# Node values made image by image in the convolution block, and the last mixture's experts moved into the edge loop

## The chip, the cores and the metric

The kernel runs on one core of a Trainium2 chip. The metric is the device time of one execution in microseconds (us). The core's engines are TensorE (PE in the rows; its weight loads are PEld), VectorE (DVE), ScalarE (ACT), GpSimd (POOL, which here issues the gathers) and SyncE (SP, which issues the plain transfers). They run their own instruction lists in order and meet at semaphores.

## The reference, cut to what matters

The network works on 8 images of 32 x 32 pixels with 64 channels, so on N = 8192 tokens. Four blocks follow one another, each added to its input: a channel attention, a mixture of 16 experts, a 3 x 3 convolution with weights of +1 and -1 behind a normalization, and a graph attention that picks two of four experts for each token:

```
h = (x @ W_gat).reshape(N, 4 heads, 4 experts)          # node values
e = leaky_relu(a_src[src] + a_dst[dst], 0.2)            # one score per edge and head
alpha = softmax of e over the edges of each dst
agg = segment_sum(h[src] * alpha, dst) + b_gat          # then a layer norm, a mean over heads, top 2 of 4
hh = gelu(x @ W1[ei] + b1[ei])                          # four experts on every token
out = out + g[:, None] * (hh @ W2[ei] + b2[ei])
```

The edge list has 262144 random pairs. Edges with a target outside 0..8191 drop out, and sources above 8191 are clamped to the last node. The four experts of the last lines don't need the edges: their outputs (`eo`) are weighted only at the end, in the stage called route.

## The kernel before

Stages follow one another, each in a block whose end all engines await. The stages that the change touches:

**convolve** (L1183). The mixture's outputs come from DRAM in 16 transfers that SP issues, then SP issues the convolution's weights (`cw`) and the rest. VectorE makes signs of the weights, adds the outputs of all images to the stream (`add_outs`, L1280), and goes through the images: `before(b)` normalizes and cuts the rows into three bf16 parts kept as float32 (`split_rows`, L395 to L398), TensorE turns them (L1342), ScalarE lays them into padded rows (L1311), TensorE convolves (L1351), and `behind(b)` adds the result, normalizes again and cuts (the tokens end in `stacks`, L1317). Behind the last image stand the cutting of the last weights and the count of edges per block of nodes (L1119 to L1144), which gives the number of turns of the edge loop.

**publish** (L1377). TensorE makes the node values of all tokens (L1446), VectorE the rows of the table that the edges gather from (L1416 to L1431), SP stores it. In the same block the four experts run for 16 groups of 512 tokens: hidden products L1475, Gelu L1504, output products L1455, back-turning L1463, and the bias L1436.

**edges** (L1525). Edges are sorted by target. One of 64 lanes holds a block of 128 target nodes; a turn takes 128 edges of each lane, so the loop has 9 turns here, and each turn has four groups of 16 lanes. GpSimd gathers one row per edge (L283: 16 gathers for a group, 64 in a turn, and one more for the next turn's keys). The gathers for the next turn start at three points of a turn: when group 2 has placed the sources (L1688), when group 3 has stepped the keys (L1716), and when group 3 has used its rows (L1804). Within a group the work is one chain between engines: TensorE turns the scores (L1892), VectorE scans them for the highest per node (L1773), TensorE turns back (L1894), VectorE cuts into parts, TensorE finds the highest (L1898, 48 small products), VectorE makes the one-hot rows of the next group (L1721, 128x2048, against node numbers in PSUM), TensorE turns these (L1854) and ScalarE copies them (L1821), VectorE cuts again, TensorE spreads it over the edges (L1905), VectorE takes the gap (L1793), ScalarE the exponential (L1837), VectorE weights the rows (L1801) and cuts them, and TensorE sums them (L1916). Beside the chain stand the next group's products (L1862, L1865, L1870), and the count of clamped edges: 64 further lanes share them, one-hot rows of node (128x2048) and of block (128x1024), multiplied in L1877.

In **route** VectorE is busy nearly all the time; the change doesn't touch it.

## Time and profile before

| | us |
|---|---|
| median of 3 runs | 2436.7 (2434.63 to 2437.78) |
| the profiled execution | 2433.66, of which its span is 2431.9 |
| convolve, from the end of the mixture to 908.4 | 211.4 |
| publish up to its experts | 15.6 |
| publish's experts | 138.5 |
| edges: the way to the first group, 1062.5 to 1171 | 108.5 |
| edges: eight turns, 1171 to 2254 | 1083.0 |
| edges: the ninth turn, in which nothing is gathered | 58.0 |
| route | 120.0 |

All stretches are counted from the span's start. Over the span TensorE is busy for 969.5 us (40%), VectorE for 1407.8 (58%), ScalarE for 481.0 (20%) and GpSimd for 901.5 (37%): no engine is the bound of the whole, so every stage has to be read by itself, and in the edge loop, where the chain goes from engine to engine, a busy share says little and the wait that ends last says what counts.

### The profile page before, as it was taken

Reading aid. Unit: us, or ns where it says so; the run is one execution under the profiler, and the core shown is the slowest. Engines: PE = TensorE matmul, PEld = TensorE weight load, DVE = VectorE, ACT = ScalarE, POOL = GpSimd, SP = SyncE. Lnnn points to the kernel's source line nnn. Section 1 sums busy time; section 2 is a strip of 40 time slices with the busy share of each in tenths; the row PEclk is TensorE's granted clock in tenths of the full one; section 3 lists DMA queues with packets and bytes.
Section 4 is the critical chain, followed back from the end, with each engine's and each line's share of the span. In section 5 each row is a group of like instructions: output and inputs, shape, how many; then the busy total and the mean of one; then the engine's idle time right before and its main releaser. Section 6 shows DMA issues by size and latency. Waiting matters only on the chain. (4 is left out here: it accounts for less than half of the span.)

```text
span 2431.9 us, 38312 instructions
## 1 busy us (share of the span) xinstructions
PE 969.5 (40%) x13313; PEld 746.3 (31%) x13313; DVE 1407.8 (58%) x2955; ACT 481.0 (20%) x957; POOL 901.5 (37%) x889
## 2 busy tenths in 40 slices
PE   1323225888835548940424242241414242331600
PEld 1222114666625542220323132231413131231500
DVE  7998998998848872120525344251625353351888
ACT  1222213454413324420101010000100010000111
POOL 0364644665520000036253535436263525345000
PEclk8555556666657769975555555555555555555555
DMA  5000001111150001001000000001000000000000
GB/s 113 14 23 19 24 28 36 43 40 40 39 108 1 35 1 18 0 6 10 5 8 6 9 6 8 8 7 10 5 9 6 9 6 9 7 8 8 2 14 22
DMA packets 113591, 46.59 MB, mean 19 GB/s; under 512 B 92503, under 2 KB 108591, under 8 KB 112802
## 3 DMA queue, kind: packets, MB, share of 16 engines
q0 software_dynamic: 27712, 20.51, 5.1%
q1 hardware_dynamic: 83666, 21.85, 4.8%
q10 hardware_dynamic: 2064, 2.10, 0.4%
q8 instruction: 111, 1.82, 0.3%
q14 instruction: 38, 0.31, 0.0%
HBM read 28.98 MB, written 15.89 MB: 18 GB/s over the span
## 5 line engine op out<-in xcount | busy, mean ns | idle before, releaser
L283 POOL DMA_INDIRECT edges_rows<-table,edges_src x576 | 545.4, 947 | 507.2 <-DVEq L1689 272.0
L183 DVE TENSOR_TENSOR sorting_keys<-sorting_keys 128x1024 f32<-128x1024 f32 (+1 forms) x392 | 372.3, 991 | 19.6 <-ACT sorting_keys L264 15.1
L1821 ACT ACTIVATE edges_hotT<-edges_hot_ps 128x1024 bf16<-128x1024 bf16 x74 | 72.6, 1022 | 929.6 <-remote 583.1
L1905 PE MATMUL edges_chain<-edges_now_parts,edges_hotT 128*128 128x4 bf16 x1728 | 74.2, 166 | 418.9 <-issue 411.0
L675 POOL DMA_INDIRECT y_rows<-mixture_yt,mixture_xin x143 | 181.4, 1268 | 132.4 <-ACT mixture_yt L890 73.9
L670 POOL DMA_INDIRECT x_rows<-mixture_sent,mixture_slot x128 | 159.0, 1243 | 156.0 <-DVE mixture_slot L732 117.5
L1905 PEld LDWEIGHTS edges_chain<-edges_now_parts,edges_hotT 128*128 128x128 bf16 x1728 | 61.7, 104 | 440.7 <-issue 440.3
L1793 DVE SCALAR_TENSOR_TENSOR edges_gap<-edges_chain,edges_score 128x64 f32<-128x64 f32 x36 | 7.9, 219 | 273.1 <-PE edges_chain L1905 273.1
L994 PE MATMUL mixture_bank<-mixture_xT,sorting_w_part 128*128 128x128 bf16 x858 | 119.5, 263 | 45.1 <-DVE mixture_hidden L817 24.8
L994 PEld LDWEIGHTS mixture_bank<-mixture_xT,sorting_w_part 128*128 x858 | 86.7, 108 | 81.0 <-issue 72.8
L1752 DVE TENSOR_TENSOR all_sums<-all_sums,edges_chain 128x320 f32<-128x320 f32 x36 | 17.6, 488 | 158.1 <-DMA mixture_xin<-x_rows 111.3
L1342 PE MATMUL convolve_turned<-all_ident,convolve_parts 128*128 128x128 f32 x256 | 52.0, 388 | 115.1 <-DVE convolve_parts L398 115.1
L1783 DVE TENSOR_TENSOR edges_found<-edges_chain,edges_none 128x64 f32<-128x64 f32 x36 | 8.1, 225 | 154.2 <-remote 142.6
L1854 PE MATMUL edges_hot_ps<-edges_ident,edges_hot 128*128 128x128 bf16 x592 | 72.6, 307 | 44.5 <-issue 23.6
L1643 POOL IOTA edges_part_i<- 128x64 int32 x1 | 0.2, 181 | 238.3 <-SPq L1534 238.3
L1436 DVE TENSOR_TENSOR all_eo<-publish_back,publish_ub 128x1024 f32 x16 | 19.6, 1225 | 118.7 <-PE publish_back L1463 118.7
L1721 DVE TENSOR_TENSOR edges_hot<-edges_node_ps,edges_local 128x2048 bf16<-128x2048 f32 x37 | 84.5, 2283 | 0.0
L1721 DVE TENSOR_TENSOR edges_hot_last<-edges_node_ps,edges_last_n 128x2048 bf16<-128x2048 f32 x37 | 84.5, 2283 | 0.0
L1342 PEld LDWEIGHTS convolve_turned<-all_ident,convolve_parts 128*128 128x128 f32 x256 | 47.0, 207 | 117.9 <-issue 117.9
L1916 PE MATMUL edges_chain<-edges_term_parts,edges_hot 128*128 128x20 bf16 x1728 | 53.0, 179 | 59.5 <-DVE edges_term_parts L1639 56.4
L1854 PEld LDWEIGHTS edges_hot_ps<-edges_ident,edges_hot 128*128 128x128 bf16 x592 | 59.4, 140 | 49.5 <-issue 49.1
L1898 PE MATMUL edges_chain<-edges_end_parts,edges_hot 128*128 128x4 bf16 x1728 | 52.1, 166 | 56.1 <-DVE edges_end_parts L1639 43.0
(380 smaller groups left out, 2511.0 us busy)
## 6 DMA issues: line engine op xcount, KB each, us to landing
edges_rows<-table,edges_src POOLq DMA_INDIRECT x576
mixture_xin<-x_rows SPq DMA_DIRECT2D x143, 49.0 KB
all_eo<-y_rows SPq DMA_DIRECT2D x16, 256.0 KB, 4.0
y_rows<-mixture_yt,mixture_xin POOLq DMA_INDIRECT x143
sorting_w<-in_L_ffn_w_dram SPq DMA_DIRECT2D x4, 512.0 KB, 8.5
x_rows<-mixture_sent,mixture_slot POOLq DMA_INDIRECT x128
out_dram<-all_x_sb SPq DMA_DIRECT2D x8, 256.0 KB
constants_src_i<-in_L_ffn_edge_index_dram SPq DMA_DIRECT2D x1, 1024.0 KB, 4.9
```

The lines of the kernel that those rows point to most:

```text
L183: self.st.mark(dve.tensor_tensor(target[half], source[0], source[1], (ALU.min, ALU.max)[half]))
L283: pool.indirect_dma_start(to, None, rows, where).then_inc(done, 16)
L670: pool.indirect_dma_start(x_rows, bass.IndirectOffsetOnAxis(ap=slot[g % 2][:, c, t:t + 1], axis=0), now[c][:, t, :], None).then_inc(scatte ...
L675: pool.indirect_dma_start(y_rows, bass.IndirectOffsetOnAxis(ap=xin[j % XB][:, ROWX - 2:ROWX - 1].bitcast(U32), axis=0), yt[j % YB][:, :], ...
L994: ins = pe.matmul(h_ps[j % 2][:, m * P:(m + 1) * P], ws[m][n][:, bass.ds(experts[j], H)], xT[j % 2][:, (n // 2) * P:(n // 2 + 1) * P], sta ...
L1342: ins = pe.transpose(turned[n][:, t * P:(t + 1) * P], stacked, ident[:, :])
L1721: return dve.tensor_tensor(to[:, :, :].rearrange("p t (n two) -> p t n two", two=2), numbers[:, 0:n].rearrange("p (n two) -> p n two", two ...
L1821: act.activation(hotT[g % 2][:, half * width:(half + 1) * width], hot_ps[half][:, :].bitcast(BF16), ACT.Copy)\
L1854: ins = pe.transpose(hot_ps[half][:, :].bitcast(BF16)[:, t * P:(t + 1) * P], hot[g][:, half * (GB // 2) + t, :], ident16[:, :])
L1898: ins = pe.matmul(found_ps[:, t * HEADS:(t + 1) * HEADS], hot[g][:, t, :], end_parts[:, n, t * HEADS:(t + 1) * HEADS], start=(n == 0), sto ...
L1905: ins = pe.matmul(now_ps[:, t * HEADS:(t + 1) * HEADS], hotT[g % 2][:, t * P:(t + 1) * P], now_parts[:, n, t * HEADS:(t + 1) * HEADS], sta ...
L1916: ins = pe.matmul(sum_ps[:, t * Q:(t + 1) * Q], hot[g][:, t, :], term_parts[:, n, t * Q:(t + 1) * Q], start=(n == 0), stop=(n == 2))
```

## The change

Three things are changed.

One: `images` takes the place of `convolve` and of publish's first part. Its loop is unrolled, the parts stay bf16 (two casts fewer per cut, turning in bf16), an image's outputs are added just ahead of its use, the node products of an image (L1408 of after) follow its turning, and node values are made for images 0 to 3, 4 to 6 and 7, each stored by itself.

Two: publish is gone. The experts run in the edge loop, in its first eight turns, one image per turn and a quarter of it (256 tokens) per group. There are now at least nine turns (there were nine before), and the loop is written twice: eight turns with experts, the rest without.

Three: clamped edges are counted in the lane of their own block. One-hot rows for them have 64 columns, for pairs of nodes; a factor of two columns (`odd16`) splits the pair. The products go to the bank that the flags use, are copied with them, and VectorE adds them up. Node numbers for the one-hot rows are bf16 in SBUF now, and one bank of PSUM takes both halves of the turned rows.

```diff
-def split_rows(dve, st, y, rough, parts, ready):
+def split_rows(dve, st, y, parts, ready):
     for n in (1, 0):
-        st.link(dve.tensor_copy(rough[:, :, :], y[:, :, :]))
-        st.mark(dve.tensor_copy(parts[:, :, n, :], rough[:, :, :]))
-        st.link(dve.tensor_tensor(y[:, :, :], y[:, :, :], rough[:, :, :], ALU.subtract))
+        st.link(dve.tensor_copy(parts[:, :, n, :], y[:, :, :]))
+        st.link(dve.tensor_tensor(y[:, :, :], y[:, :, :], parts[:, :, n, :], ALU.subtract))
...
             for b in range(B):
                 for c in range(2):
...
+                if b == 0:
+                    for half in range(2):
+                        sp.dma_start(cw[half * C:(half + 1) * C, :].rearrange("c (a d) -> c a d", d=C),
...
+            add_outs(0)
+            before(0)
+            dve.wait_ge(loaded, 64)
...
+                if b + 2 < B:
+                    add_outs(b + 2)
+                if b == 2:
+                    starts.find_lanes(dve)
+                if b == 4:
+                    starts.count_inside(dve)
+                if b == 5:
+                    nodes(0)
+                    starts.most_turns(dve, turns_ps)
+            nodes(1)
+            nodes(2)
...
-                    if g == LAST - 1:
-                        dve.wait_ge(keys_turned, k + 2)
-                        place_sources(st, slice(0, LAST * GB), src_ready[0])
...
+                    st.link(dve.tensor_tensor(counts[:, tiles(g), :], counts[:, tiles(g), :],
+                                              fresh[g % 2][:, 2 * P:].rearrange("p (t two) -> p t two", two=2), ALU.add))
+                    if g == LAST - 1:
+                        dve.wait_ge(keys_turned, k + 2)
+                        place_sources(st, slice(0, LAST * GB), src_ready[0])
...
+                    one_hot_last(nxt)
                     dve.wait_ge(ends_turned, at(g))
                     split(dve, st, end_parts, end_ps, left[:, :], end_parts_ready)
                     one_hot(nxt)
...
-                    one_hot_last(st, nxt)
+                    dve.wait_ge(decay_ready, at(g))
+                    by_head = sums[:, tiles(g), :].rearrange("p t (h k) -> p t h k", h=HEADS)
+                    st.mark(dve.tensor_tensor(by_head, by_head,
+                                              decay[:, :, :].unsqueeze(3).to_broadcast([P, GB, HEADS, NE + 1]), ALU.mult))
                     dve.wait_ge(now_ready, at(g))
...
                     if g > 0:
                         add_sums(g - 1)
+                        if with_outs:
+                            add_bias(g - 1)
...
+            def hide(k, g):
+                act.wait_ge(hidden_ready, k * GROUPS + (g + 1))
+                for e in range(K):
+                    act.activation(hidden[:, e, :], hidden_ps[:, e * QT * P:(e + 1) * QT * P], ACT.Gelu, bias=ub1[:, e:e + 1])\
+                        .then_inc(hidden_made, 1)
...
+            def hidden_products(k, g):
+                tokens = [s[:, bass.ds(k * (TB * P) + g * QT * P, QT * P)] for s in stacks]
+                for e in range(K):
+                    for m in range(3):
+                        ins = pe.matmul(hidden_ps[:, e * QT * P:(e + 1) * QT * P], us[m][:, e * H:(e + 1) * H], tokens[m // 2],
+                                        start=(m == 0), stop=(m == 2))
+                ins.then_inc(hidden_ready, 1)
+
+            def out_products(nth):
+                wait_apart(pe, hidden_made, nth * K + K, spare)
+                for t in range(QT):
+                    for e in range(K):
+                        ins = pe.matmul(out_ps[:, (t * K + e) * C:(t * K + e + 1) * C], hidden[:, e, t * P:(t + 1) * P],
+                                        u2[:, e, :], start=True, stop=True)
+                ins.then_inc(outs_ready, 1)
...
-                    turn_hot(nth + 1, nxt)
+                    turn_hot(nth + 1, nxt, 0)
                     wait_apart(pe, now_parts_ready, nth + 1, spare)
...
                     ins.then_inc(now_ready, 1)
+                    turn_hot(nth + 1, nxt, 1)
+                    if with_outs:
+                        hidden_products(k, g)
                     spread_ad(nth + 1, nxt)
...
                     ins.then_inc(sum_ready, 1)
+                    if with_outs:
+                        wait_apart(pe, biased, nth + 1, spare)
+                        out_products(nth)
```

Three places show what moved. The first is TensorE's list in one group of the edge loop, before the change, from the turned scores to the next group's turned scores (`edges_hot` are one-hot rows, `edges_hotT` the same turned).

```order
L1892 MATMUL edges_side<-all_ident,edges_score 64x128
L1894 MATMUL edges_chain<-all_ident,edges_ends 128x64
L1898 MATMUL edges_chain<-edges_end_parts,edges_hot 128x4 x48
L70 ISA
L1854 MATMUL edges_hot_ps<-edges_ident,edges_hot 128x128 x16
L1905 MATMUL edges_chain<-edges_now_parts,edges_hotT 128x4 x48
L70 ISA
L1862 MATMUL edges_side<-edges_ad_parts,edges_hotT 128x4 x48
L1865 MATMUL edges_side<-edges_one,edges_hot 128x1 x16
L1870 MATMUL edges_spread_ps<-edges_flags,edges_spread_far 64x128
L1870 MATMUL edges_spread_ps<-edges_flags,edges_spread 64x128
L1877 MATMUL edges_times_ps<-edges_hot_block,edges_hot_last 128x64 x16
```

Behind these rows stand only the sum (L1916) and the next group's L1892. The second place is the same list after the change, from the spreading products (L1876 is the old L1905) to the next group's turned scores.

```order
L1876 MATMUL edges_chain<-edges_now_parts,edges_hotT 128x4 x48
L70 ISA
L1810 MATMUL edges_hot_ps<-edges_ident,edges_hot 128x128 x8
L1838 ISA
L1838 MATMUL edges_hidden_ps<-graph_stack,graph_u_part 128x256 x2
L1838 REGISTER_ALU
L1838 MATMUL edges_hidden_ps<-graph_stack,graph_u_part 128x256 x10
L70 ISA
L1818 MATMUL edges_side<-edges_ad_parts,edges_hotT 128x4 x48
```

```order
L1889 MATMUL edges_chain<-edges_term_parts,edges_hot 128x20 x48
L70 ISA
L1846 MATMUL edges_out_ps<-graph_u,edges_hidden 128x64 x8
L1863 MATMUL edges_side<-all_ident,edges_score 64x128
L1865 MATMUL edges_chain<-all_ident,edges_ends 128x64
```

Half of the turning now stands behind the spreading products, twelve hidden products stand ahead of the next group's products, and eight output products stand between the sum and the next group's scores. The third place is ScalarE's list in one group, after the change (L1756 copies turned one-hot rows, L1765 and L1767 are the two exponentials, L1761 copies the flags, L1772 is the Gelu).

```order
L1756 ACTIVATE edges_hotT<-edges_hot_ps 128x1024
L1765 ACT_TABLE_LOAD
L1765 ACTIVATE edges_decay<-edges_fall 128x64
L1767 ACTIVATE edges_weight<-edges_gap 128x64
L1760 REGISTER_ALU
L1761 ACTIVATE edges_fresh<-edges_spread_ps 64x288
L1772 ACT_TABLE_LOAD
L1772 ACTIVATE edges_hidden<-edges_hidden_ps,graph_ub 128x256 x4
```

Before the change the list had no table load within a group, and no Gelu: the same rows read copy, copy, decay, weight, flags.

## Rows read from the trace of the kernel before

**Rows 1.** Windows: two stages, busy time by engine, granted clock, DMA share, GB/s.
```profile
924.00:1062.50 138.50, 122.46 (x429) 38.53 (x427) 19.69 (x17) 57.11 (x76) 0.00 (x0) 1.00 0.07 5
1171.00:2254.00 1083.00, 345.17 (x7820) 294.08 (x7818) 440.93 (x1137) 95.42 (x168) 492.54 (x520) 0.50 0.07 7
```

**Rows 2.** Timeline, start of convolve (start, duration, idle before, what ended it).
```profile
697.63 15.33 SPq L1232 DMA_DIRECT2D all_eo<-y_rows  x16
...
717.64 0.46 DVE L1245 TENSOR_SCALAR convolve_cw<-convolve_cw 128x576 f32<-128x576 f32 x1 [29.01 <-DMA convolve_cw<-in_L_conv_kernel_dram]
...
730.70 0.43 DVE L396 CAST convolve_parts<-convolve_rough 128x512 f32<-128x512 bf16 x1
...
733.62 10.12 DVE L1280 TENSOR_TENSOR all_x_sb<-all_x_sb,all_eo 128x512 f32<-128x512 f32 x14
734.14 3.64 PE L1342 MATMUL convolve_turned<-all_ident,convolve_parts 128*128 128x128 f32 x16 [44.68 <-DVE convolve_parts L398]
...
752.27 0.69 DVE L1262 TENSOR_TENSOR all_x_sb<-all_x_sb,convolve_conv 128x512 f32 x1 [0.16 <-DVE convolve_parts L398]
```

**Rows 3.** Timeline, end of convolve and start of edges.
```profile
885.42 0.69 DVE L1262 TENSOR_TENSOR all_x_sb<-all_x_sb,convolve_conv 128x512 f32<-128x512 f32 x1 [8.52 <-PE convolve_conv L1351]
...
897.96 1.29 DVE L1119 TENSOR_SCALAR convolve_less<-convolve_lane_rows,convolve_field_i 128x2048 bf16<-128x2048 f32 x1
...
1062.70 0.18 POOL L1643 IOTA edges_part_i<- 128x64 int32 x1 [238.34 <-SPq L1534]
```

**Rows 4.** Timeline, one group of the edge loop with no gather beside it.
```profile
1310.99 0.42 PE L1892 MATMUL edges_side<-all_ident,edges_score 128*64 128x128 f32 x1
...
1316.34 1.86 PE L1854 MATMUL edges_hot_ps<-edges_ident,edges_hot 128*128 128x128 bf16 x16 [0.78 <-DVE edges_hot L1721]
...
1317.38 1.94 ACT L1821 ACTIVATE edges_hotT<-edges_hot_ps 128x1024 bf16<-128x1024 bf16 x2 [10.58 <-PE edges_hot_ps L1854]
...
1318.15 2.29 DVE L1721 TENSOR_TENSOR edges_hot_last<-edges_node_ps,edges_last_n 128x2048 bf16<-128x2048 f32 x1
1318.28 1.42 PE L1905 MATMUL edges_chain<-edges_now_parts,edges_hotT 128*128 128x4 bf16 x48
...
1321.48 0.22 DVE L1793 SCALAR_TENSOR_TENSOR edges_gap<-edges_chain,edges_score 128x64 f32<-128x64 f32 x1
1321.71 1.01 PE L1877 MATMUL edges_times_ps<-edges_hot_block,edges_hot_last 128*128 128x64 bf16 x16
...
1321.84 0.48 DVE L1798 TENSOR_TENSOR all_sums<-all_sums,edges_decay 128x320 f32<-128x320 f32 x1
...
1325.14 1.43 PE L1916 MATMUL edges_chain<-edges_term_parts,edges_hot 128*128 128x20 bf16 x48 [2.42 <-DVE edges_term_parts L1639]
...
1326.42 0.40 PE L1892 MATMUL edges_side<-all_ident,edges_score 128*64 128x128 f32 x1
```

**Rows 5.** Timeline, groups 2 and 3 of the same turn, with gathers.
```profile
1351.99 0.23 DVE L1793 SCALAR_TENSOR_TENSOR edges_gap<-edges_chain,edges_score 128x64 f32<-128x64 f32 x1 [1.92 <-PE edges_chain L1905]
...
1357.77 0.40 PE L1892 MATMUL edges_side<-all_ident,edges_score 128*64 128x128 f32 x1
...
1409.50 0.23 DVE L1793 SCALAR_TENSOR_TENSOR edges_gap<-edges_chain,edges_score 128x64 f32<-128x64 f32 x1 [31.62 <-PE edges_chain L1905]
...
1411.59 1.11 POOL L283 DMA_INDIRECT edges_rows<-table,edges_src  x1 [8.19 <-DVEq L1804]
...
1430.30 0.39 PE L1892 MATMUL edges_side<-all_ident,edges_score 128*64 128x128 f32 x1 [14.97 <-issue]
```

**Rows 6.** Timeline, mixture: a table load and the exponential behind it.
```profile
78.41 1.28 ACT L857 ACT_TABLE_LOAD   x1
79.70 0.21 ACT L857 ACTIVATE mixture_gap_exp<-mixture_gap 128x8 f32<-128x8 f32 x1
```

**Rows 7.** Groups by form, publish's experts: the Gelu (busy, mean ns, idle before).
```profile
L1504 ACT ACTIVATE publish_hidden<-publish_h,publish_ub 128x512 f32<-128x512 f32 x48 | 33.0, 687 | 58.8 <-PE publish_h L1475 58.8
```

**Rows 8.** One line, mixture: one float32 product in two passes, 444 to 449.
```profile
L1002 PE MATMUL mixture_turned<-sorting_u,mixture_hidden x2: 421/421/421, 445.9 to 446.1; 128*128 x2
```

More of the change, by code:

```diff
@@ L1282, in _ @@
[L1282 to L1295 removed]
+            st.link(dve.memset(signs[0:C, 1, :], 0.0))
```

639 lines of the change are left out of this document (287 added, 352 removed).

## The prediction

> **What bounds the kernel now.** I read the page first: no engine is busy for more than 58% of the span, so I went by stages. The windows [rows 1] show that publish's experts hold 138.5 us in which VectorE and GpSimd nearly rest and TensorE is at its full clock, 1.00; in the edge loop it has 0.50, the lower of its two levels (1.2 GHz), in all eight turns. Next I read the timeline of one group of the loop [rows 4]. Its chain runs from the turned scores at 1310.99 to the next ones at 1326.42, 15.43 us, and at its end TensorE waits 2.42 us for VectorE's parts. Call T the end of the spreading products L1905: 1318.28 + 1.42 = 1319.70. From the scores to T are 8.7 us, from T to the next scores 6.7. VectorE takes the gap only 1.8 us after T, because it first makes the one-hot rows of the clamped edges. Last I read the groups with gathers [rows 5]: while GpSimd issues them, TensorE's products and their signals come late (VectorE waits 31.62 us for L1905). Three bursts of 16, 33 and 16 gathers make most of a turn's 1083.0 / 8 = 135.4 us; the third alone runs from 1411.59 until about the scores at 1430.30. A burst begins where the program lets it, so what is put between the bursts lengthens the turn.
>
> **What goes: convolve and publish.** In an image's time, 19.0 us on average from the first `behind` at 752.27 to the last at 885.42 [rows 2, 3], VectorE loses four casts of 0.43 and gains its share of the additions, 10.12 / 7 = 1.45 us. So an image stays near 18.8. The first image no longer waits 29.01 us for the convolution's weights: its outputs are added and cut in that time. VectorE then waits for the attention weights all the same, which SP issues behind the 16 outputs (697.63 + 15.33 = 713), and cuts the last weights (about 4 us, what 12.5 us from 885.42 to 897.96 leave beside one `behind`). I put the first `behind` at 733, 19 us earlier. Seven images (18.8 each, the last without additions) and what moves in between, the lanes and their count (10, from the 10.4 us between 897.96 and the stage's end at 908.4) and the first node values (5, an estimate from publish's first 15.6 us, half of the images), bring the last one to 733 + 130 + 15 = 878; the wait of 8.52 us there loses the difference between turning in float32 (3.64) and bf16 (1.86 for 16 in the loop [rows 4]), which gives 876. With 8 us for the `behind` and some 7 for turning, 24 node products, the last node values and their store, edges begins at 891 instead of 1062.70: **-171 us**. If the count and the node values find waits to fill, it is -182; if each image waits longer, -160.
>
> **What comes: a group between bursts.** Up to T little changes. VectorE has the bias of the group before (0.3 us on the chain) and the one-hot rows for clamped edges (1024 elements) ahead of its parts. The nearest rows for a one-hot row are the old one, 2.29 us for 2048 elements against float32 numbers in PSUM [rows 4], and the comparison of the lanes, 1.29 us for 2048 from SBUF to bf16 [rows 3]. I take 1.29, since the new numbers lie in SBUF and are shorter, so 0.7 for the half; then the parts start 0.4 later, the next one-hot rows are done 1.0 sooner, and T stays where it was to 0.1 us. With 2.29 it comes 1.4 later.
> The Trainium skill ("VectorE: DVE Perf Modes", "What auto-detection actually checks", and the table behind it) says that a two-source operation runs at two elements per cycle where all tensors are 16-bit with step 1, and gives 1.22 us for 2048. The rows here show no such operation; by the page's figure the sum stays the same.
>
> From T on two chains run side by side. On the first, the second half of the turning (8 of 16, 0.93 us) stands behind L1905, ScalarE must copy it (1.94 / 2 = 0.97) before it reaches the exponentials, then load their table (1.28 [rows 6]), then make the decay (0.21 for a small tile); VectorE now waits for that decay, scales the sums (0.48) and only then takes the gap. With 0.2 for signals that is T + 4.1 instead of T + 1.8. From gap to sum are 3.66 us as before (1321.48 to 1325.14), so the sum runs from T + 7.8 to T + 9.2.
> On the second, TensorE does 0.93 of turning, then 12 hidden products of 256 columns: 16 of 128 columns take 1.86, so these take about 2.7; then what took from 1319.70 to 1322.72 before, 3.0, less 0.5 for smaller counts. Flags are ready at T + 6.2. ScalarE copies them (0.4), loads Gelu's table (1.28) and makes four Gelu tiles of 128x256. Bounds for one are 0.21 and 0.687 (128x512, [rows 7]); I take 0.44. That is T + 9.7. The output products are eight float32 products with 128x128 weights, like L1002, whose two passes start 0.2 us apart at this clock [rows 8]: 16 passes, 3.5 us. They stand ahead of the next scores, which so start at T + 13.3 instead of T + 6.7: **+6.6 us per seam**.
>
> A turn has four seams. Those behind groups 0 and 1 cost 6.6 each. Behind group 2, T is at 1351.9 and the scores came at 1357.77, 5.8 later; now 13.3, so +7.5. Behind group 3, T is at 1409.5 and the third burst began at 1411.59, once the rows were weighted; that now comes at T + 5.4 (the gap at 4.1 and 1.3 more), +3.3. In the burst the next scores came 18.7 us after its start, when the sum's signal arrived. Now flags, Gelu and output products lie in the burst too: between 18.7 and 30 us, I take 24, +5.3. Sources and keys are placed later in their groups (behind the scan and the counts), +1.4. Together **+30.7 us per turn, +246 in eight**. The ninth turn has no experts, but the turning, copy and decay stand ahead of the gap there too: +4.
>
> Sum: 2433.7 (the profiled execution) - 171 + 250 = 2512.7. That execution lies 3.0 below the runs' median and inside their spread, as near as makes no matter; I predict **2513 us**. Experts that had 138.5 us to themselves get 246 us in the loop, since each part of them stands on the chain.
>
> **Rivals.**
> 1. One-hot rows stay at 2.29 us. Then T comes 1.4 later in two seams and part of a third, 4 us per turn and in the ninth turn as well: 2513 + 35 = 2548. For it: the only two-source comparison in the trace takes that long. Against: the new operands.
> 2. TensorE's clock rises in the loop. In publish, with products of 512 columns, it was at 1.00; in the loop at 0.50 throughout [rows 1]. Hidden and output products are long ones and might raise it. If it stands at 1.00 between bursts, turning, hidden and output products take half (3.5 us less per seam, of which ScalarE's chain lets 2.5 through), and the short products up to T perhaps 1.5 less. So 6.6 becomes 2.6 in two seams, 7.5 becomes 3.5, the burst's part loses 3 and the rest stays: 14.4 per turn, 2433.7 - 171 + 8 x 14.4 + 2 = 2380. This is the case that ends faster. It decides from 21 us per turn on, (171 - 4) / 8, so if more than about 60% of that gain comes. Against it: the loop's stretches of seven products in a row never raised it.
> 3. The bursts hurt more. If all 20 added products of group 3, 28 passes, are issued there at the pace of L1905's products in the second burst (48 in most of 31.62 us, 0.66 each), that seam costs 18 instead of 5.3: 2513 + 8 x 13 = 2615.
> 4. A table switch costs more than its load: something of the order of the load itself again before the next instruction, on both chains, of which the first is partly covered. That would be 1.4 us more at each of four seams, 45 us: 2558. Rows speak against it, the exponential starts 0.01 us after its load ends [rows 6]. The Trainium skill ("ScalarE: Activation LUTs", "What ACT_TABLE_LOAD costs") gives 1.28 us for the load and 1.38 for a drain, 2.66 per switch; the trace agrees with the load and shows no drain.
> 5. The gain of the front and the loss in the loop cancel: 2437 within 0.2%, which needs a turn's cost near 21 us.
>
> **How the numbers follow.** Forecast 0.45, one-hot rows at 2.29 0.13, clock 0.23, bursts 0.07, switch 0.05, cancel 0.05; 0.02 for what I don't see. A measurement of this kernel tells 0.2%, 5 us, from no change. Faster are the clock's cases but those that cancel (0.22), the same 0.05, slower all the rest, 0.73. The range reaches from 2395 (most of the clock's cases lie below or near it) to 2570, which leaves out the bursts and the lower half of the clock. Inside the forecast itself, with 24 to 37 us per turn and -160 to -182 in front, lie 2448 to 2575; it is why a slower kernel is likely but its size is not sure.
>
> **What would show it.** Edges' first instruction on GpSimd near 891. In a group without gathers: the two exponentials behind a table load, the gap over 4 us after the spreading products, and the next scores about 13 after them, directly behind output products of some 3.5 us. A turn of about 166 us. Wrong if ScalarE's Gelu ends before the sum does, if the granted clock in the loop leaves 0.50, or if the bursts' own length changes.

## The result

The changed kernel takes 2473.75 us (median of eight runs, 2471.49 to 2481.27). The kernel before takes 2435.63 beside it (ten runs, 2430.28 to 2439.79). The ratio is 1.0161 [1.0148, 1.0174], so the change costs 38 us; forecast were 2513 us, a cost of 77. The profiled execution took 2474.37 us, its span 2472.5.

Windows of the changed kernel: the stage of the images up to the edges, and the eight turns with experts (columns as in [rows 1]).

```profile
697.00:887.00 190.00, 73.60 (x1601) 71.26 (x1601) 152.63 (x294) 63.28 (x81) 2.09 (x3) 0.64 0.27 43
985.80:2281.20 1295.40, 527.26 (x8712) 436.10 (x8712) 351.07 (x1176) 227.46 (x353) 503.26 (x520) 0.51 0.06 6
```

Two opposite changes stand here. Ahead of the edges 190 us take the place of 365.5 (convolve and publish, 697 to 1062.5). But 138.5 of these 365.5 were the experts, which are moved and not saved; what is left took 227.0 us before, so 37 us are saved here. Which of the changes to the images saves them was not tried apart. The eight turns take 1295.4 instead of 1083.0 us, 212.4 more. TensorE is busy in them for 182 us more, and its granted clock is 0.51 against 0.50 [rows 1]: still the lower of its two levels, 1.2 GHz.

Timeline of the changed kernel: the first image, the last image, the first instruction of the edges.

```profile
721.94 0.46 DVE L1314 TENSOR_SCALAR images_cw<-images_cw 128x576 f32<-128x576 f32 x1 [9.21 <-DMA images_att<-in_L_ffn_att_dst_dram]
...
736.50 0.69 DVE L1282 TENSOR_TENSOR all_x_sb<-all_x_sb,images_conv 128x512 f32<-128x512 f32 x1
...
871.41 0.69 DVE L1282 TENSOR_TENSOR all_x_sb<-all_x_sb,images_conv 128x512 f32<-128x512 f32 x1 [9.56 <-PE images_conv L1397]
...
887.15 0.23 POOL L1558 IOTA edges_part_i<- 128x128 int32 x1 [103.00 <-SPq L1442]
```

The first `behind` was at 752.27 and is now at 736.50, the last was at 885.42 and is now at 871.41 [rows 2, 3]. The edges begin at 887.15 instead of 1062.70 [rows 3], 175.6 us earlier.

Timeline of the changed kernel: one group without gathers (answers to [rows 4]).

```profile
1329.44 0.42 PE L1863 MATMUL edges_side<-all_ident,edges_score 128*64 128x128 f32 x1
...
1332.84 1.22 DVE L1640 TENSOR_TENSOR edges_hot<-edges_node,edges_local 128x2048 bf16<-128x2048 bf16 x1
...
1336.58 1.42 PE L1876 MATMUL edges_chain<-edges_now_parts,edges_hotT 128*128 128x4 bf16 x48 [1.20 <-DVE edges_now_parts L1554]
1337.86 1.01 PE L1810 MATMUL edges_hot_ps<-edges_ident,edges_hot 128*128 128x128 bf16 x8
...
1338.91 1.02 ACT L1756 ACTIVATE edges_hotT<-edges_hot_ps 128x1024 bf16<-128x1024 bf16 x1 [2.48 <-PE edges_hot_ps L1810]
1339.95 1.28 ACT L1765 ACT_TABLE_LOAD   x1
1341.24 0.26 ACT L1765 ACTIVATE edges_decay<-edges_fall 128x64 f32<-128x64 f32 x1
1341.53 0.49 DVE L1721 TENSOR_TENSOR all_sums<-all_sums,edges_decay 128x320 f32<-128x320 f32 x1 [5.00 <-ACT edges_decay L1765]
...
1344.44 0.40 ACT L1761 ACTIVATE edges_fresh<-edges_spread_ps 64x288 f32<-64x288 f32 x1 [1.76 <-PE edges_spread_ps L1830]
1344.86 1.28 ACT L1772 ACT_TABLE_LOAD   x1
1345.61 1.43 PE L1889 MATMUL edges_chain<-edges_term_parts,edges_hot 128*128 128x20 bf16 x48 [1.21 <-DVE edges_term_parts L1554]
1346.16 1.57 ACT L1772 ACTIVATE edges_hidden<-edges_hidden_ps,graph_ub 128x256 f32<-128x256 f32 x4
1347.87 3.65 PE L1846 MATMUL edges_out_ps<-graph_u,edges_hidden 128*128 128x64 f32 x16 [0.83 <-ACT edges_hidden L1772]
1351.31 0.42 PE L1863 MATMUL edges_side<-all_ident,edges_score 128*64 128x128 f32 x1
```

Follow what ended each wait. T, the end of L1876, is 1338.00. The second copy of the turned rows, a table load and the decay stand ahead of VectorE, which waits 5.00 us for them. On the second chain the flags, a table load and four Gelu tiles end at 1347.73; TensorE has waited for them 0.83 us, makes its output products, and only then turns the next scores, 13.31 us after T.

The start of each L1863 (L1892 before) gives the length of each seam, from one group's scores to the next group's. The seams 0 to 1 and 1 to 2 have no gathers in them and are called free. Mean of the eight turns, in us, with two experiments told of below:

```
seam              before   after   no experts   split outputs
group 0 to 1       16.0     21.4      16.4          16.0
group 1 to 2       15.4     21.3      15.7          17.2
group 2 to 3       31.4     37.8      32.6          34.1
group 3 to 0       72.6     81.5      77.5          81.1
turn              135.4    161.9     142.2         148.4
```

Timeline of the changed kernel: a group 3, with the second burst of gathers (1232.51 to 1274.12) and the start of the third (answers to [rows 5]).

```profile
1226.91 0.42 PE L1863 MATMUL edges_side<-all_ident,edges_score 128*64 128x128 f32 x1
...
1232.51 0.94 POOL L283 DMA_INDIRECT edges_krow<-keys_dram,edges_at_i  x1 [19.65 <-DVE edges_at_i L1635]
...
1244.23 0.38 PE L1810 MATMUL edges_hot_ps<-edges_ident,edges_hot 128*128 128x128 bf16 x2 [0.84 <-issue]
...
1251.99 0.37 PE L1838 MATMUL edges_hidden_ps<-graph_stack,graph_u_part 128*128 x1 [1.51 <-issue]
...
1273.18 0.94 POOL L283 DMA_INDIRECT edges_rows<-table,edges_src  x1 [0.30 <-issue]
1279.35 1.02 ACT L1756 ACTIVATE edges_hotT<-edges_hot_ps 128x1024 bf16<-128x1024 bf16 x1 [42.01 <-remote]
1280.52 1.42 PE L1818 MATMUL edges_side<-edges_ad_parts,edges_hotT 128*128 128x4 bf16 x48 [28.16 <-ACT edges_hotT L1756]
1281.98 0.49 DVE L1721 TENSOR_TENSOR all_sums<-all_sums,edges_decay 128x320 f32<-128x320 f32 x1 [44.02 <-ACT edges_decay L1765]
1284.47 1.00 POOL L283 DMA_INDIRECT edges_rows<-table,edges_src  x1 [10.35 <-DVEq L1731]
...
1300.67 0.49 DVE L1671 TENSOR_TENSOR all_sums<-all_sums,edges_chain 128x320 f32<-128x320 f32 x1 [14.77 <-remote]
```

TensorE has turned the second half of the rows by 1244.61, but ScalarE copies them at 1279.35, 5.2 us after the burst's last gather: the products run, and the signal that they are done comes behind the burst. Everything from the copy on then still has to follow. It is the same in group 2, the group before, beside the first burst (1192.42 to 1212.85):

```profile
1201.30 0.28 PE L1810 MATMUL edges_hot_ps<-edges_ident,edges_hot 128*128 128x128 bf16 x1 [0.45 <-issue]
...
1205.56 0.58 PE L1838 MATMUL edges_hidden_ps<-graph_stack,graph_u_part 128*128 x2 [0.63 <-issue]
...
1215.49 1.02 ACT L1756 ACTIVATE edges_hotT<-edges_hot_ps 128x1024 bf16<-128x1024 bf16 x1 [18.60 <-remote]
```

The turning ends at 1201.58, the hidden products run inside the burst, and the copy comes 13.9 us after the turning, 2.6 behind the last gather.

### The profile page after: what moved, and what is told of

It is laid out like the page before. It is cut to its first block and busy times, and to the rows that moved or that the text cites. A ratio compares the mean times of both kernels' runs of the same rounds, so it can differ in the third digit from the quotient of the medians.

```text
span 2472.5 us, 38675 instructions
## 1 busy us (share of the span) xinstructions
PE 998.8 (40%) x13763; PEld 828.8 (34%) x13763; DVE 1270.2 (51%) x2950; ACT 550.7 (22%) x1060; POOL 912.6 (37%) x889
## 5 line engine op out<-in xcount | busy, mean ns | idle before, releaser
L183 DVE TENSOR_TENSOR sorting_keys<-sorting_keys 128x1024 f32<-128x1024 f32 (+1 forms) x392 | 372.4, 992 | 19.0 <-ACT sorting_keys L264 14.4
L1721 DVE TENSOR_TENSOR all_sums<-all_sums,edges_decay 128x320 f32<-128x320 f32 x36 | 17.7, 492 | 580.6 <-ACT edges_decay L1765 550.9
L1756 ACT ACTIVATE edges_hotT<-edges_hot_ps 128x1024 bf16<-128x1024 bf16 x74 | 75.8, 1024 | 1019.1 <-PE edges_hot_ps L1810 539.7
L1818 PE MATMUL edges_side<-edges_ad_parts,edges_hotT 128*128 128x4 bf16 x1776 | 55.2, 166 | 336.6 <-ACT edges_hotT L1756 281.9
L1818 PEld LDWEIGHTS edges_side<-edges_ad_parts,edges_hotT 128*128 128x128 bf16 x1776 | 53.2, 102 | 348.7 <-issue 347.3
L1846 PE MATMUL edges_out_ps<-graph_u,edges_hidden 128*128 128x64 f32 x512 | 118.8, 420 | 23.0 <-ACT edges_hidden L1772 18.4
L1846 PEld LDWEIGHTS edges_out_ps<-graph_u,edges_hidden 128*128 128x128 f32 x512 | 112.8, 329 | 25.3 <-issue 24.5
L1838 PE MATMUL edges_hidden_ps<-graph_stack,graph_u_part 128*128 x384 | 97.7, 407 | 40.1 <-issue 39.4
L1671 DVE TENSOR_TENSOR all_sums<-all_sums,edges_chain 128x320 f32<-128x320 f32 x36 | 17.6, 488 | 174.8 <-remote 90.9
L1675 DVE TENSOR_TENSOR all_eo<-edges_out_ps,graph_ub 128x512 f32 x32 | 22.1, 692 | 141.9 <-PE edges_out_ps L1846 101.3
L1876 PE MATMUL edges_chain<-edges_now_parts,edges_hotT 128*128 128x4 bf16 x1728 | 54.5, 166 | 66.4 <-DVE edges_now_parts L1554 34.0
L1869 PEld LDWEIGHTS edges_chain<-edges_end_parts,edges_hot 128*128 128x128 bf16 x1728 | 49.1, 104 | 93.5 <-issue 93.5
L1838 PEld LDWEIGHTS edges_hidden_ps<-graph_stack,graph_u_part 128*128 128x128 bf16 x384 | 49.4, 137 | 81.0 <-issue 67.1
L1876 PEld LDWEIGHTS edges_chain<-edges_now_parts,edges_hotT 128*128 128x128 bf16 x1728 | 50.7, 104 | 72.9 <-issue 72.9
```

Of the source, the lines that this page charges most:

```text
L183: self.st.mark(dve.tensor_tensor(target[half], source[0], source[1], (ALU.min, ALU.max)[half]))
L1756: act.activation(hotT[g % 2][:, half * width:(half + 1) * width], hot_ps[:, :].bitcast(BF16), ACT.Copy)\
L1818: ins = pe.matmul(ad_ps[:, t * HEADS:(t + 1) * HEADS], hotT[g % 2][:, t * P:(t + 1) * P], ad_parts[:, n, g * GB + t, :], start=(n == 0), s ...
L1838: ins = pe.matmul(hidden_ps[:, e * QT * P:(e + 1) * QT * P], us[m][:, e * H:(e + 1) * H], tokens[m // 2], start=(m == 0), stop=(m == 2))
L1846: ins = pe.matmul(out_ps[:, (t * K + e) * C:(t * K + e + 1) * C], hidden[:, e, t * P:(t + 1) * P], u2[:, e, :], start=True, stop=True)
L1869: ins = pe.matmul(found_ps[:, t * HEADS:(t + 1) * HEADS], hot[g % 2][:, t, :], end_parts[:, n, t * HEADS:(t + 1) * HEADS], start=(n == 0), ...
```

## The experiments

**The loop without experts.** Hidden products, Gelu, output products and bias are left out of the loop, so the experts are not computed; their outputs' memory is filled with zeros early, by GpSimd. Everything else of the change stays.

```diff
             with dve.Fori(0, B) as k:
-                turn(k, True)
+                turn(k, False)
```

(The same on ScalarE and TensorE.)

> The changed kernel with the loop without experts in all nine turns; the experts' outputs are left out (that memory is filled with zeros early, by GpSimd while it rests). It sizes what the experts cost in the loop, and what the rest of the change costs there. Theory of the chain: only the experts' parts behind the spreading products make the turn long; the ninth turn of the changed kernel (groups of 16.2 and 15.8 us) shows what is left. Turn: 16.2 + 15.8 + about 33 + about 75 = 140 us instead of 161.7, so 2474 - 8 x 21.6 = 2301 us. Rival, the loop is long since the turning in halves, the wait for the decay and the later keys hold it, experts or not: a turn stays above 150, 2380 us or more.

Measured: 2314.47 us (one run), 159.9 below the changed kernel's profiled execution. Expected by the chain were 2301 and a turn of 140; the turn is 142.2, and the rival's 2380 is refuted. The difference is more than the 138.5 us that the experts had to themselves before [rows 1]. By the table above they cost 5.0, 5.6 and 5.2 us in the first three seams; the rest of the change, with turning, copy and decay ahead of the gap, costs 0.3 to 0.4 in the free ones and 1.2 behind group 2. The fourth seam can't be read from the means. Without experts the second and third bursts stand in one row, without a pause (they merge), in four of eight turns, and these seams take 81.0 to 81.6 us. With a pause of 7.5 to 8.8 us the other three take 70.4 to 73.7, as before the change (72.6, where each turn has a pause of 8.0 to 8.2); the last one, with a pause of 5.4, takes 77.8. In the changed kernel only one turn has no pause (85.5), the other seven, with 8.2 to 10.4 us, take 80.9 on average. So among turns with a long pause the experts cost about 8 us in this seam, and 24 us in a turn: (21.4 + 21.3 + 37.8 + 80.9) - (16.4 + 15.7 + 32.6 + 72.5), the last the mean of those three.

As they ran, though, the eight turns without experts take 1137.6 us, 54.5 more than before the change, and with experts 157.9 more than that. Counted in turns with a long pause, the rest of the change costs 14 us (137.1 for 135.4 a turn) and the experts 8 x 24 = 194. Both ways the experts take more in the loop than where they were; how much of the loss is theirs, 157.9 - 138.5 = 19 us or 194 - 138.5 = 55, depends on whom the merged bursts are put down to. No run keeps the experts in their stage and makes the rest of the change.

**Relu in place of Gelu.** Relu needs no table load beside the exponential. The experts' hidden values are then others.

```diff
-                    act.activation(hidden[:, e, :], hidden_ps[...], ACT.Gelu, bias=ub1[:, e:e + 1])
+                    act.activation(hidden[:, e, :], hidden_ps[...], ACT.Relu, bias=ub1[:, e:e + 1])
```

> The changed kernel with a Relu in place of the Gelu, so that the experts' hidden values are others and no table is loaded within a group. It takes the two table loads of 1.28 us per group away and nothing else. Theory of the chain: both loads lie on it. Between groups 0 and 1 and between 1 and 2 the next scores come 1.3 us sooner, behind group 2 about 1.1, and the third burst begins 1.3 sooner with about 2 us gained there: 5.8 us per turn, 46 in all, 2428 us. Rival, added TensorE instructions are what counts, since they are caught in the gathers' bursts: no change, 2474. Rival, a switch costs its load and a drain of the same size: 11 us per turn, 2386.

Measured: 2447.39 us (one run), 27 below the changed kernel; expected by the chain were 46. The seams behind groups 0 to 2 lose 1.4, 1.2 and 1.4 us, each about one load of 1.28. Both loads are gone here, so the run alone doesn't tell them apart; with TensorE's wait for Gelu in the rows above it says that Gelu's load stands on the chain and the exponential's is covered, since the sum ends before Gelu does. Behind group 3 nothing is gained (82.4 against 81.5), where the expectation had about 2 us: the third burst comes sooner and runs up to the second. In three turns the two merge and in three more the pause is 3.2 to 5.4 us, and these six seams take 82.6 to 84.2; the two with a pause of 6.7 and 7.4 take 78.5 and 78.8. In this comparison a switch costs what its row shows, with no second term of that order behind it.

**Output products later.** Those of groups 0 to 2 move into the next group: four behind its turned scores, four behind its turned ends. Group 3's stay.

```diff
                     pe.transpose(score_ps, ...).then_inc(score_turned, 1)
+                    if with_outs and g > 0:
+                        out_products(nth - 1, (0,))
                     wait_apart(pe, ends_ready, nth + 1, spare)
                     pe.transpose(end_ps, ...).then_inc(ends_turned, 1)
+                    if with_outs and g > 0:
+                        out_products(nth - 1, (1,))
...
                     ins.then_inc(sum_ready, 1)
-                    if with_outs:
-                        wait_apart(pe, biased, nth + 1, spare)
-                        out_products(nth)
+                    if with_outs and g == LAST:
+                        out_products(nth, (0, 1))
```

> The changed kernel with the eight output products of groups 0 to 2 in TensorE's idle time of the next group, four behind the turned scores and four behind the turned-back ends; their bias goes behind the one-hot rows. Group 3 stays as it was. Theory of the chain: the next scores no longer wait for Gelu and output products but start at the sum's end, 4.2 us sooner, of which 0.8 is given back ahead of the search: 3.4 us in two seams, about 4 in the third, 10.6 per turn, 85 in all, 2389 us, below the kernel before. Rival, the number of TensorE's instructions and the bursts set the time: as many products, some of them moved towards a burst, 2474 us or more.

Measured: 2379.88 us median (2378.65 to 2400.06), ratio to the kernel before 0.9775 [0.9759, 0.9791]. Expected by the chain were 2389. The same work in another place takes 94 us less than the changed kernel and is faster than the kernel before. This bears out the chain: what counted was that the output products stood ahead of the next scores. Seams (of the profiled execution, the longest of the runs): 16.1, 19.4, 34.7, 82.7. Three of its eight turns have a short pause or none between the second and third bursts, which is why the last seam is longer than the changed kernel's; the other runs were not profiled. Timeline of this kernel, the start of group 1:

```profile
1304.84 1.57 ACT L1772 ACTIVATE edges_hidden<-edges_hidden_ps,graph_ub 128x256 f32<-128x256 f32 x4
...
1306.56 1.94 PE L1848 MATMUL edges_out_ps<-graph_u,edges_hidden 128*128 128x64 f32 x8 [1.56 <-ACT edges_hidden L1772]
1308.43 0.37 PE L1870 MATMUL edges_chain<-all_ident,edges_ends 64*128 64x64 f32 x1
1308.83 0.23 DVE L1550 CAST edges_end_parts<-edges_chain 128x64 bf16<-128x64 f32 x1 [2.14 <-PE edges_chain L1870]
```

The first four products wait 1.56 us for Gelu and take 1.94, with the turning of the ends behind them; VectorE waits 2.14 for it. Group 0, which has no output products, takes 16.1.

**Weights first.** ScalarE makes decay and weight ahead of the second copy, so that the third burst can start earlier.

```diff
-                    copy_hot(nth, nxt)
+                    copy_hot(nth, nxt, 0)
                     weigh(k, g)
+                    copy_hot(nth, nxt, 1)
```

> The changed kernel with ScalarE's two exponentials ahead of its copy of the second half of the turned rows, so that the gap no longer waits for that copy. Theory of the chain: between groups without gathers nothing changes, since Gelu and output products end last there. In group 3 the rows are used sooner, so the third burst joins the second; what waits for TensorE's signals then waits for the end of both, as in one turn of the changed kernel's trace that took 4 us longer than its neighbours. So 0 to 4 us longer per turn, 2474 to 2506 us. Rival, as the prediction's step has it, an earlier third burst is a gain of its own, 3.3 us per turn: 2447 us.

Measured: 2506.79 us (one run), 32 slower than the changed kernel, just past the far end of what the chain allowed for; the rival's 2447 is refuted. The seam behind group 3 grows to 85.8 in all eight turns, the free seams stay (21.5, 21.4). Timeline of this kernel, within the second burst:

```profile
1238.08 0.94 POOL L283 DMA_INDIRECT edges_krow<-keys_dram,edges_at_i  x1 [20.14 <-DVE edges_at_i L1635]
...
1267.25 0.26 ACT L1766 ACTIVATE edges_weight<-edges_gap 128x64 f32<-128x64 f32 x1 [22.82 <-issue]
...
1289.12 1.02 ACT L1755 ACTIVATE edges_hotT<-edges_hot_ps 128x1024 bf16<-128x1024 bf16 x1 [21.61 <-issue]
```

The weight is made inside the burst, the third burst follows the second without a pause (of 1 us in one turn), and 49 gathers stand in a row for 61.8 us. What is left of the group's chain then lies in or behind them. The pause between the bursts, in which copy, decay and weight get through, is so worth 4.9 us a turn here (85.8 against 80.9), and 8 to 9 without experts (81.0 to 81.6 against 72.5).

**Node numbers in float32.** One edit: the numbers that VectorE compares.

```diff
-        node16 = a.sb("node16", [P, P], BF16)
+        node16 = a.sb("node16", [P, P])
```

> The changed kernel with one edit: the node numbers that VectorE compares for the one-hot rows are float32 in SBUF instead of bf16. It asks what the new operands are worth, and whether VectorE's one-hot rows stand on the chain. Prediction's term (T 1.4 us later in two seams and part of a third, and in the ninth turn): the 128x2048 comparison goes from 1.22 to about 2.3 us, the 128x1024 one from 0.69 to about 1.2, T comes 1.1 to 1.6 later in each group without gathers, the turn 3 to 5 us longer, 2474 + 24 to 42 = 2498 to 2516. Rival: VectorE has slack there (it waits for TensorE's products both before and behind these rows), then the time stays within 5 us of 2474.

Measured: 2525.28 us (one run), 51 above the changed kernel. Groups by form, this kernel and then the changed one:

```profile
L1640 DVE TENSOR_TENSOR edges_hot<-edges_node,edges_local 128x2048 bf16<-128x2048 f32 x37 | 84.4, 2282 | 0.0
L1640 DVE TENSOR_TENSOR edges_hot_last<-edges_node,edges_high 128x1024 bf16<-128x1024 f32 x37 | 45.2, 1223 | 2.0 <-DVE edges_src L1606 1.4
```

```profile
L1640 DVE TENSOR_TENSOR edges_hot<-edges_node,edges_local 128x2048 bf16<-128x2048 bf16 x37 | 45.1, 1218 | 0.0
L1640 DVE TENSOR_TENSOR edges_hot_last<-edges_node,edges_high 128x1024 bf16<-128x1024 bf16 x37 | 25.5, 689 | 2.0 <-DVE edges_src L1606 1.4
```

2282 against 1218 ns. The free seams grow by 1.0 and 1.3 us, the ninth turn by 3.5, near the prediction's first rival (1.4 a seam); the seam behind group 2 loses 0.8. Most of the rest comes from bursts: they merge in all eight turns here, and the seam behind group 3 goes from 81.5 to 85.9. That part, 8 x 4.5 = 36 of the 51 us, neither side had expected.

**Split outputs.** The output products of groups 0 to 2 in three pieces in the next group, at places where TensorE waits.

```diff
                     pe.transpose(end_ps, ...).then_inc(ends_turned, 1)
+                    if with_outs and g > 0:
+                        out_products(nth - 1, 0, 3)
...
                     turn_hot(nth + 1, nxt, 0)
+                    if with_outs and g > 0:
+                        out_products(nth - 1, 3, 5)
...
                     turn_hot(nth + 1, nxt, 1)
+                    if with_outs and g > 0:
+                        out_products(nth - 1, 5, QT * K)
```

> The changed kernel with the output products of groups 0 to 2 moved into the next group, as in the run with later outputs, but cut into three pieces that lie where TensorE waits for VectorE or behind the spreading products: three behind the turned ends, two behind the first half of the turning, three behind the second half; the bias behind the cut of the maxima. In the run with later outputs the first four stood ahead of the turned ends and waited for Gelu, so that groups 1 and 2 still took 19.5 and 34.6 us against 16.1 for group 0, which has none. Theory (the loop's time is the chain's; TensorE's work in its waits is free): groups 1 and 2 lose 3.0 and 2.0 to 2.5 us, the turn goes from 153.0 to about 147.5, the time to 2380 - 44 = 2336 (2325 to 2350). Rival (TensorE's own queue is what fills a group, wherever the pieces stand): no gain, 2370 to 2385.

Measured: 2361.56 us (2356.03 to 2362.6), ratio 0.969 [0.9664, 0.9716]. Group 1 loses 2.2 us (3.0 expected), group 2 only 0.6 (2.0 to 2.5). The turn comes to 148.4, near the 147.5 expected, but in part by luck: 1.6 of the 4.5 us come behind group 3, where no bursts merge here. The time missed the range, since the expectation took the turn of the longest run of the kernel with later outputs (152.9) with the median of its runs. Neither theory's time came, but the direction was the chain's. Timeline of this kernel, group 1:

```profile
1298.57 1.51 PE L1848 MATMUL edges_out_ps<-graph_u,edges_hidden 128*128 128x64 f32 x6
...
1302.13 1.06 PE L1848 MATMUL edges_out_ps<-graph_u,edges_hidden 128*128 128x64 f32 x4
...
1303.55 1.42 PE L1883 MATMUL edges_chain<-edges_now_parts,edges_hotT 128*128 128x4 bf16 x48 [0.35 <-DVE edges_now_parts L1554]
...
1305.63 1.49 PE L1848 MATMUL edges_out_ps<-graph_u,edges_hidden 128*128 128x64 f32 x6
...
1312.58 1.43 PE L1898 MATMUL edges_chain<-edges_term_parts,edges_hot 128*128 128x20 bf16 x48 [0.60 <-DVE edges_term_parts L1554]
```

The waits of TensorE for VectorE are used up: 0.35 and 0.60 us are left of 1.20 and 1.21. Group 1 still takes 1.2 us more than group 0; which of the pieces costs them was not tried.

**Attention weights early.** The same, with the loads of the attention weights ahead of the outputs of images 1 to 7.

```diff
                 if b == 0:
                     for half in range(2):
                         sp.dma_start(cw[half * C:(half + 1) * C, :]...).then_inc(loaded, 16)
+                    for n, v in enumerate((att_src, att_dst)):
+                        sp.dma_start(att[:, n, :], ...).then_inc(loaded, 16)
```

> The same, and the attention weights are loaded ahead of the mixture's outputs of images 1 to 7 instead of behind them. In the changed kernel VectorE waits 9.21 us for them before the first image's convolution can be followed. Theory (SP's queue sets the end of that wait, and the first image sets all later ones): edges begin 7 to 9 us earlier, near 879, and the time is 7 to 9 us below the run with split outputs. Rival: the wait moves on to the next image's outputs or to the last weights, then less than 3 us are gained.

Measured: 2356.46 us (2355.44 to 2357.09), ratio 0.9675 [0.9651, 0.9699], 5.1 below the median of the split outputs, whose runs reach down to 2356.03. The front gave little: the edges begin 0.8 us sooner, 2.5 if counted from the stage's start, which was 1.7 us later in this execution. The rival is right. Timeline of this kernel, start of the images:

```profile
722.22 0.17 DVE L404 CAST graph_wg_part<-graph_wg 128x16 bf16<-128x16 f32 x1 [6.90 <-DMA graph_u<-in_L_ffn_W_dram]
```

The wait of 9.21 us moved to the next thing that VectorE needs from the same queue, the last weights. The rest is in the loop, where the seam behind group 3 is 80.5 on average instead of 81.1; why is not shown.

**Third burst late.** The same, but the third burst is let go when group 3's sums have landed.

```diff
-                    dve.sem_inc(rows_read, 1)
+                    if g < LAST:
+                        dve.sem_inc(rows_read, 1)
...
                     if g == LAST:
                         add_sums(g)
+                        dve.sem_inc(rows_read, 1)
```

> The same as the run with split outputs and early attention weights, but the third burst of gathers is let go only when group 3's sums have landed, not when its rows have been weighted. It asks whether a turn pays for the gathers wherever they lie, and what merged second and third bursts cost. Theory (TensorE's signals that are due well inside a burst come only at its end, so a burst costs nearly its length wherever it lies, and a merged one 4 us more): bursts 2 and 3 never merge, the last seam falls from 81 to about 70, since the third burst now starts at its end, but group 0 behind it, in which that burst then lies, takes 14 to 18 us more; the turn changes by -4 to +5 us, the time by -30 to +40. Rival (only the place of a burst costs, and group 0's chain up to T goes on beside it): group 0 takes under 8 us more, the turn loses 5 to 10 us, the time 40 to 80.

Measured: 2339.53 us (2331.13 to 2341.14), ratio 0.9598 [0.9567, 0.9629], the fastest of all. The seam behind group 3 falls from 80.5 to 64.0, group 0 behind it rises from 16.1 to 30.2, and a turn goes from 147.8 to 145.4 (means of turns 2 to 8 here). So the burst of 20 us costs 14 in group 0, where 16 were saved. Timeline of this kernel:

```profile
1255.20 0.94 POOL L283 DMA_INDIRECT edges_rows<-table,edges_src  x1 [12.01 <-DVEq L1736]
...
1259.55 0.39 PE L1868 MATMUL edges_side<-all_ident,edges_score 128*64 128x128 f32 x1 [1.40 <-DVE edges_score L1685]
...
1278.01 0.23 DVE L1709 TENSOR_TENSOR edges_found<-edges_chain,edges_none 128x64 f32<-128x64 f32 x1 [13.84 <-remote]
...
1289.09 0.42 PE L1868 MATMUL edges_side<-all_ident,edges_score 128*64 128x128 f32 x1
```

Group 0 starts beside the burst, and VectorE then waits 13.84 us for TensorE's products until the burst is over. The theory that a burst costs most of its length wherever it lies holds; the seam behind group 3 fell further than expected (64 for 70). The eighth turn's third burst now lies in the ninth turn, which takes 62.4 instead of 48.1 us. So eight bursts cost 14.1 us each where 16.4 are saved, 18 us in all, near the 17 measured.

## Why the prediction was right in direction and wrong in size

**Front.** Forecast -171, measured -175.6. The first `behind` came 3.5 us later than forecast (736.5 for 733), the last one 5 to 7 sooner (871.4 for 878 or 876). The count and the node values didn't find waits to fill, as the sentence on -182 would have had it: between one `behind` and the next are 16.9 to 17.6 us in four images, where 18.8 were forecast, 18.7 in the one with the lanes, 25.2 in the one with the count and 22.1 in the one with the first node values. What was wrong is the price of a plain image, and VectorE waits 9.56 us for the last one's convolution. Of the 175.6 us, 138.5 are the experts.

**A group up to T.** Forecast unchanged at 8.7 us, measured 8.56 in the group shown. The one-hot rows took 1.22 and 0.69 us. The rule of the Trainium skill ("VectorE: DVE Perf Modes", "What auto-detection actually checks"), two elements per cycle where all tensors are 16-bit, is borne out by these rows: 1.22 us with all tensors 16-bit, 2.28 with one operand in float32.

**From T to the next scores.** Forecast T + 13.3, measured 13.31 in the group shown, and 12.5 to 13.5 (12.9 on average) in the sixteen groups 0 and 1. Its steps came as well: the gap at T + 3.9 (4.1; in group 0 at T + 2.5, where the exponential's table is loaded earlier), Gelu's end at T + 9.7 (9.7), 3.65 us of output products (3.5). That Gelu and not the sum ends last is shown by the wait of 0.83 and borne out by the run with Relu, that the output products stand on the chain by the run that moves them.

**The seams: this is the mis-sized term.** "+30.7 us per turn" came to 26.5, which in eight turns is 33 of the 39 us by which the forecast was too high. Of its parts, +6.6 behind groups 0 and 1 came to 5.4 and 5.9. The forecast took both from one seam, of 15.4 us, where group 0's is 16.0 on average, and its T + 13.3 lies in the upper half of what occurs.

Behind group 2, +7.5 and its share of the +1.4 for sources and keys came to 6.4, a near number by another way. The forecast left T where it was and put 13.3 us behind it. In the changed kernel the spreading products run early in the burst: T comes 10 to 12 us after the scores instead of 25.5, and the next scores 26 to 28 us after T. What holds this seam is the second copy, which comes behind the burst. From the last gather to the next scores are 14.2 us instead of 9.6, the burst starts 1.2 later, and it is 0.7 longer. The second half of the turning and the hidden products run beside the gathers and cost next to nothing there: without experts 9.3 of the 14.2 us are left, and the 4.9 between them are filled by Gelu's load (1.28) and the output products (3.65).

Behind group 3, 3.3 + 5.3 and the keys came to 8.9, of which 0.6 are the one turn whose bursts merge. In the other seven the second burst starts 0.8 later and is 0.7 longer, the third follows 9.6 us behind it instead of 8.1 (+1.5 for +3.3), and the next scores stand 24.0 to 24.1 us behind its start instead of 18.8 on average; in the turn shown 1284.47 and 1308.49. So the 24 was met exactly, but the prediction took it from a range of 18.7 to 30 without a reason, which is luck. Merging was in no part of the forecast; it is what the runs with other orders turned on. Nor was the longer burst: "if the bursts' own length changes" was a sign of being wrong, and the first two bursts grew from 19.7 to 20.4 and from 40.9 to 41.7 us, 1.4 us of a turn.

**The ninth turn.** Forecast +4, measured +1.2 in the three seams that it has (48.4 for 47.2). Turning, copy and decay ahead of the gap cost less than their durations; the free seams of the loop without experts, +0.3 each, say the same. Another 2.3 us came behind the loop.

In sum -175.6 + 0.3 on the way to the first scores + 212.4 + 3.5 = +40.6 between the profiled spans, where -171 + 250 were forecast. That it is slower and not faster hangs on where the output products stand: the run that moves them is 94 us below the changed kernel and below the kernel before. That experts cost more in the loop than in a stage of their own is shown too, 158 to 194 us against 138.5. Not each part of them is on the chain, as the prediction's last words on the sum have it: Gelu's load and the output products are, the hidden products were not tried by themselves, and behind group 2 nothing is left for them to cost.

**Rivals.** One-hot rows at 2.29: refuted; its price of 35 us was 51 when tried, for the most part by merged bursts. The clock: refuted, 0.51; its sum has a slip, since by its own terms 2 x 2.6 + 3.5 + 8.6 - 3 + 1.4 are 15.7 us per turn and not 14.4, and the time 2390 and not 2380. Bursts at 18 us: refuted; the seam grew by 8.9. The switch that costs more than its load: refuted, the Gelu starts 0.02 us behind its load at 1346.14, and Relu saves one load a seam. The Trainium skill ("ScalarE: Activation LUTs", "What ACT_TABLE_LOAD costs") gives 1.28 us for the load and 1.38 for a drain; the trace agrees with the 1.28 us and shows no drain. Cancelling at 21 us a turn was the nearest of them: 26.5 came.

What stays open is why a signal of TensorE's is late in a burst. The traces show that it is, not by what.

## What to carry to other kernels

Work that has a stage to itself can cost more when it is spread over a loop, if each piece is placed ahead of the loop's next link; the same pieces one link later, for the most part in waits of the engine that makes them, turned 1.6% slower into 3.1% faster. Read each seam of such a loop by itself, over all turns, and take the price from the mean and not from one group. And ask of every earlier or later release which transfers it lets go: a burst that starts sooner cost more here, one that starts later less.

## What the runs showed of the hardware

In a burst of gathers issued by GpSimd TensorE's products still run, with pauses of 0.4 to 1.5 us between them in the turn shown, but its signals to other engines come late where they are due well inside it. Those for ScalarE's second copy came 13.9 and 34.7 us after the products' end, 2.6 and 5.2 behind the last gather. Not all wait for a burst to end: the sums of group 3 ended at 1287.48 and VectorE took them at 1300.67, 3.5 us ahead of the third burst's end, and in the run with weights first the weight was made at 1267.25, in a row of gathers that went on to 1299.9. There the wait for the spreading products ended 21 us after they did. So 33 + 16 gathers in a row hold a group for 85.8 us, and the same with a pause between them for 79 to 82.

A gather can take longer beside VectorE's one-hot rows. Timeline, the kernel before and then the changed one:

```profile
1362.78 2.28 DVE L1721 TENSOR_TENSOR edges_hot<-edges_node_ps,edges_local 128x2048 bf16<-128x2048 f32 x1
1363.76 0.94 POOL L283 DMA_INDIRECT edges_rows<-table,edges_src  x1 [0.30 <-issue]
```

```profile
1233.38 1.22 DVE L1640 TENSOR_TENSOR edges_hot<-edges_node,edges_local 128x2048 bf16<-128x2048 bf16 x1
1233.75 1.67 POOL L283 DMA_INDIRECT edges_rows<-table,edges_src  x1 [0.30 <-issue]
```

With the node numbers in PSUM the gather takes its usual 0.94 us, with bf16 numbers in SBUF 1.67, and with float32 numbers in SBUF 2.0 (the run with node numbers in float32). That fits the 0.7 us by which the first two bursts grew.
